# Wide attention with V beside the output bank, squares on GpSimd, and misc reads one step later

**Profiler page.** One profiled execution on the slowest core, in us unless ns is written; L12 is line 12 of the kernel. 1 busy time (PEld: TensorE's weight loads), 2 busy tenths in 40 slices (PEclk: granted clock), 3 DMA queues, 4 the chain that ended last, 5 costly groups with the idle time before them and its releaser, 6 DMA issues.

```text
span 719.6 us, 11842 instructions
## 1 busy us (share of the span) xinstructions
PE 657.9 (91%) x4208; PEld 437.4 (61%) x4208; DVE 444.3 (62%) x1260; ACT 390.6 (54%) x1099; POOL 160.8 (22%) x199
## 2 busy tenths in 40 slices
PE   6999999999989899999787689899999999999996
PEld 3655666676566576576465456565677767844544
DVE  2888686665686767777986357786414355485502
ACT  4765565865765855855653337666444345243311
POOL 1132101143345146246233033200000000000100
PEclk9999999999999999999999789999999999999999
DMA  9200000000000000000000000480000000000000
GB/s 290 83 1 1 0 2 0 1 2 0 1 1 2 1 1 2 0 2 1 1 1 2 1 1 1 140 298 1 1 1 1 1 1 0 1 1 0 5 11 15
DMA packets 12729, 15.78 MB, mean 22 GB/s; under 512 B 2168, under 2 KB 9216, under 8 KB 12288
## 3 DMA queue, kind: packets, MB, share of 16 engines
q1 hardware_dynamic: 12384, 14.88, 6.3%
q10 hardware_dynamic: 288, 0.16, 0.1%
HBM read 14.51 MB, written 0.52 MB: 21 GB/s over the span
## 4 chain that ended last, share of the span: by engine, by line
PE 66%; DVE 18%; ACT 10%; issue 3%; POOL 2%; DMA 0%; POOLq 0%; SPq 0%; DVEq 0%; ACTq 0%
PE ring L832 8%; PE ptb L843 7%; PE ring L906 7%; ACT arena L624 5%; PE obank L971 5%; PE ring L861 5%; PE ptb L959 5%; PE misc L925 4%; DVE arena L1273 4%; PE ring L997 3%; DVE arena L1290 3%; PE misc L890 2%; PE ring L851 2%; PE ring L743 2%; PE obank L987 2%
## 5 line engine op out<-in xcount | busy, mean ns | idle before, releaser
L624 ACT ACTIVATE arena<-ring,arena 128x256 f32<-128x256 f32 x256 | 129.0, 514 | 44.5 <-DVE arena L1273 39.9
L1273 DVE TENSOR_REDUCE arena<-ring 128x4 f32<-128x1024 f32 x56 | 68.5, 1223 | 82.8 <-PE ring L906 82.8
L1251 DVE COPY arena<-ptb 128x512 f32<-128x512 f32 x128 | 81.7, 680 | 1.7 <-PE ptb L959 1.7
L1290 DVE TENSOR_SCALAR arena<-arena 128x256 f32<-128x256 f32 x256 | 79.9, 358 | 0.0
L906 PE MATMUL ring<-arena 64*128 64x256 f32 x512 | 73.8, 406 | 6.4 <-ACT arena L624 6.4
L959 PE MATMUL ptb<-ident,arena 128*128 128x128 f32 x512 | 70.2, 280 | 6.2 <-DVE arena L1251 6.2
L971 PE MATMUL obank<-arena 128*64 128x256 f32 x512 | 69.9, 394 | 4.1 <-ACT arena L597 3.7
L571 ACT ACTIVATE arena<-ring,arena 128x512 f32<-128x512 f32 x64 | 42.4, 688 | 49.7 <-PE ring L832 48.5
L959 PEld LDWEIGHTS ptb<-ident,arena 128*128 128x128 f32 x512 | 56.4, 142 | 20.9 <-issue 19.5
L843 PEld LDWEIGHTS ptb<-arena 128*128 128x128 f32 x512 | 59.1, 192 | 3.9 <-issue 3.3
L906 PEld LDWEIGHTS ring<-arena 64*128 64x128 f32 x512 | 45.4, 188 | 25.6 <-issue 23.1
(11 more groups left out here) (238 smaller groups left out, 1145.6 us busy)
## 6 DMA issues: line engine op xcount, KB each, us to landing
arena<-in_M_w_dram SPq DMA_DIRECT2D x16, 256.0 KB, 4.3
arena<-in_F_h_dram SPq DMA_DIRECT2D x2, 1024.0 KB, 9.0
arena<-in_B_wkv_dram SPq DMA_DIRECT2D x1, 1024.0 KB, 10.1
arena<-in_F_w_dram SPq DMA_DIRECT2D x3, 256.0 KB, 7.1
rows<-in_rows_dram SPq DMA_DIRECT2D x1, 612.0 KB, 8.9
arena<-in_A_wv_dram SPq DMA_DIRECT2D x1, 512.0 KB, 4.8
x_res<-in_x_dram SPq DMA_DIRECT2D x1, 512.0 KB, 8.1
ctx_tok<-in_ctx_dram SPq DMA_DIRECT2D x1, 512.0 KB, 9.2
```

Of the source, the lines that this page charges most:

```text
L624: ins = nc.scalar.activation(probs[g % 4][:, c, h, :], ring[:, ring_at["S", g, h] % RING, c * S:(c + 1) * S], ACT.Exp, bias=negmax[:, i, q ...
L1251: nc.vector.tensor_copy(probsT[g % 2][:, :, :, c * P:(c + 1) * P].rearrange("p h k q -> p (h k) q"), ptb[:, c, :].rearrange("p (k q) -> p ...
L1273: ins = nc.vector.tensor_reduce(dst[:, i1, q1, :, :].rearrange("p c h -> p h c"), ring[:, r:r + 2, :].rearrange("p h (c k) -> p h c k", c= ...
L1290: ins = nc.vector.tensor_scalar(a, a, rsum[:, i, q, k // 2, k % 2:k % 2 + 1], None, ALU.mult)
```

**Starting point.**

- three runs, us: 720.54, 719.05, 720.76 (median 720.54)
- profiled execution, us: 721.37, its span 719.6
- mean granted TensorE clock: 0.986 of full
- busy share: TensorE 91%, VectorE 62%, ScalarE 54%, GpSimd 22%
- wide attention: from 4.5 to about 400 us
- DMA: 15.8 MB, nearly all in the first 30 us and around 450 us

**Reference program.**

```python
x = _layernorm(x + attn(x))        # 16 heads of 64, biases, softmax over 256 keys, projection by Wo (1024 x 128)
x = _layernorm(x + xattn(x, ctx))
# xattn:
xn = layer_norm(x, ln_in_g, ln_in_b);  cn = layer_norm(context, ln_ctx_g, ln_ctx_b)
q = xn @ Wq;  k, v = jnp.split(cn @ Wkv, 2, axis=-1)
k = jnp.concatenate([k, nk], axis=2);  v = jnp.concatenate([v, nv], axis=2)   # one null key and value
q = l2_normalize(q) * q_scale;  k = l2_normalize(k) * k_scale
attn = softmax(q @ k.T * 8.0);  out = layer_norm((attn @ v) @ Wo, ln_out_g, ln_out_b)
```

**Change tried.** It moves and splits work of the wide attention:
- V is projected in eight pieces of 256 columns, one in each step, into obank columns 256 to 511 beside O. ScalarE copies both under one semaphore (`o_free` now counts steps).
- ScalarE no longer squares. GpSimd squares K and Q from the copies in SBUF, one step behind, in pieces of 128x512; VectorE sums each key piece (`ksum`, four pieces). The query squares are summed over partitions by "sq": 8 matmuls of 256 columns with a 0/1 matrix of 32 columns into four 32-row groups of misc, a copy by ScalarE, and one step later "sqT": two transposes and two null matmuls.
- The pair of step s comes behind the scores in TensorE's order, and the misc extras come last in the step; VectorE reads them at the start of its next step, ahead of the minima (until step 63, then as before).
- out is split in halves of four pairs of heads, at s0+8, s0+9 and s0+14, s0+15 (last batch 12, 13), summed by VectorE.
- K moves to s0-12 to s0-9 with three buffers instead of two; the query's scale moves to the copy of the keys; the null key's row is made in four steps; two y buffers.

```diff
-        extras[s0 - 4 + r if bb else (1, 2, 3, 3)[r]].append(("V", bb, r))
-                if cross:
-                    extras[s0 - 10 + r].append(("K", b, r))
+            for r in range(8):
+                v_at[s0 + 1 + r] = (bb, r)
+            if cross:
+                for r in range(4):
+                    extras[s0 - 12 + r].append(("K", b, r))
                     extras[s0 - 8 + r].append(("Q", b, r))
-                    ssq_at[s0 - 6 + r] = (b, r)
+                    dve_extras[s0 - 9 + r].append(("ksum", b, r))
+                    pool_extras[s0 - 5 + r].append(("khat", b, r))
+                pool_extras[s0 - 6].append(("krn", b, 0))
+                extras[s0 - 4].append(("sq", b, 0))
+                extras[s0 - 3].append(("sqT", b, 0))
...
+            for r, at in enumerate((8, 9, 12, 13) if last else (8, 9, 14, 15)):
+                extras[s0 + at].append(("out", bb, r))
...
+                dve_extras[s0 + (16 if last else 17)].append(("norm2", b, 0))
+                dve_extras[s0 + (17 if last else 18)].append(("cnorm", b, 0))
+                extras[s0 + (19, 20, 22, 19)[b]].append(("CX", b, 0))
...
```

ScalarE:

```diff
+                    if 1 <= s - 1 <= NP + TL:
+                        act.wait_ge(o_done, s - 1)
+                        if s - 1 in v_at:
+                            bb, r = v_at[s - 1]
+                            ins = nc.scalar.copy(vtok[bb % 2][:, r % 2, r // 2 * S:(r // 2 + 1) * S], obank[:, S:2 * S])
...
+                            ins = nc.scalar.activation(kT[s % 2][:, :], misc[:, 0:S], ACT.Copy, scale=nqk[:, 0:1])
...
-                            nc.scalar.activation(ksq[:, c * H + hf * 8:c * H + hf * 8 + 8, :].rearrange("p h a -> p (h a)"), src, ACT.Square)
...
-                            nc.scalar.activation(qsq[:, 2 * r:2 * r + 2, :], a, ACT.Square)
...
```

TensorE, behind the scores:

```diff
+                    if 3 <= s < NP:
+                        pair(s)
...
+                    if 1 <= s <= NP + TL:
+                        if s >= 2:
+                            pe.wait_ge(o_free, s - 1)
...
+                        if s in v_at:
...
+                            ins = nc.tensor.matmul(obank[:, S:2 * S], src, (A_wv if bb < B else B_wkv)[:, o:o + S], start=True, stop=True)
                         ins.then_inc(o_done, 1)
...
```

TensorE, last in the step:

```diff
+                        elif kind == "out":
+                            c, half_q = r % 2, r // 2
...
+                            pe.wait_ge(o_free, PAIRS * b + TL + 4 * half_q + 4)
...
+                        elif kind == "sq":
+                            pe.wait_ge(qsq_ready, 4 * (b + 1))
+                            pe.wait_ge(consts_ready, 2)
+                            for t_ in range(2):
+                                for j in range(4):
+                                    ins = nc.tensor.matmul(misc[32 * j:32 * j + 32, 0:S], blk[:, t_, :], qsq[:, 4 * t_ + j, :],
+                                                           start=t_ == 0, stop=t_ == 1, skip_group_check=True)
+                        elif kind == "sqT":
+                            pe.wait_ge(misc_free, misc_at["sq", b, 0] + 1)
+                            pe.wait_ge(null_ready, 1)
...
```

VectorE, behind the copies of the probabilities, and the key sums:

```diff
+                    if 1 <= s <= OVER:
+                        from_misc(s - 1)
...
+                            nc.vector.tensor_reduce(kss[:, o:o + H // 2], ksq[:, r % 2, :, :], AX.X, ALU.add).then_inc(ksum_part, 1)
...
```

GpSimd, first in the step:

```diff
+                    for e in ring_extras.get(s - 1, []):
+                        kind, b, r = e
+                        pool.wait_ge(ring_free, ring_at[e] + 1)
+                        if kind == "K":
+                            if r >= 2 or b >= 1:
+                                pool.wait_ge(ksum_part, 4 * b + r - 1)
+                            else:
+                                pool.wait_ge(null_ready, 1)
+                            k2 = ktok[b % 3][:, r // 2, (r % 2) * 512:(r % 2 + 1) * 512].rearrange("p (h a) -> p h a", a=A)
+                            nc.gpsimd.tensor_tensor(ksq[:, r % 2, :, :], k2, k2, ALU.mult).then_inc(ksq_ready, 1)
+                        else:
+                            if b >= 1 and r == 0:
+                                pool.wait_ge(misc_done, misc_at["sq", b - 1, 0] + 1)
+                            q2 = qT_all[b % 2][:, 2 * r:2 * r + 2, :]
+                            nc.gpsimd.tensor_tensor(qsq[:, 2 * r:2 * r + 2, :], q2, q2, ALU.mult).then_inc(qsq_ready, 1)
...
```

More of the change, by code:

```diff
@@ L134, in decoder @@
         hat = sb("hat", [P, NC, D])
-        y = sb("y", [P, CB, D])
+        ys = [sb("y%d" % i, [P, CB, D]) for i in range(2)]
         y2, xhat = sb("y2", [P, CB, D]), sb("xhat", [P, CB, D])
@@ L215, in decoder @@
         pool_extras = {s: [] for s in range(STEPS)}
-        ssq_at = {}
+        v_at = {}
         for bb in range(2 * B):
             s0, b, cross = PAIRS * bb, bb % B, bb >= B
-            for r in range(4):
-                extras[s0 - 4 + r if bb else (1, 2, 3, 3)[r]].append(("V", bb, r))
-                if cross:
-                    extras[s0 - 10 + r].append(("K", b, r))
-                    extras[s0 - 8 + r].append(("Q", b, r))
-                    ssq_at[s0 - 6 + r] = (b, r)
-            if cross:
[L226 to L240, removed]
@@ L250, in nulls @@
+        extras[11].append(("C", 1, 0))
+        dve_extras[9].append(("null_value", 0, 0))
+        for r, at in enumerate((11, 13, 15, 17)):
+            dve_extras[at].append(("null_key", 0, r))
+        extras[13].append(("NV", 0, 0))
+        misc_extras = {s: [e for e in extras[s] if e[0] not in ("K", "Q")] for s in extras}
+        ring_extras = {s: [e for e in extras[s] if e[0] in ("K", "Q")] for s in extras}
         def nulls(b, q):
-            o = 4 * PAIRS + 4 * q
+            o = 4 * q
@@ new lines, in _ @@
+                        if g >= 0:
+                            bb, q = g // PAIRS, g % PAIRS
+                            pe.wait_ge(pt_free, CB * (g + 1))
+                            for kc in range(CB):
+                                for h in range(2):
+                                    ins = nc.tensor.matmul(obank[h * A:(h + 1) * A, 0:S], vtok[bb % 2][:, kc, (2 * q + h) * A:(2 * q + h + 1) * A],
+                                                           probsT[g % 2][:, h, kc, :], start=kc == 0, stop=kc == CB - 1)
@@ L1028, in _ @@
                 nc.vector.tensor_scalar(cols[:, 0:PAIRS], cols[:, 0:PAIRS], -float(A) ** -0.5, None, ALU.mult).then_inc(consts_ready, 1)
[L1029 to L1031 removed]
+                ch.step(nc.vector.memset(blk[:, :, :], 0.0))
+                for i in range(2):
+                    nc.vector.memset(blk[0:A, i, 2 * i:2 * i + 1], 1.0)
+                    nc.vector.memset(blk[A:P, i, 2 * i + 1:2 * i + 2], 1.0)
                 lns = [0]
```

395 lines of the change are left out of this document (197 added, 198 removed).

**Predicted.** TensorE was taken to bound the kernel. From 719.6 us of span, 26.9 came off in steps 4 to 63, 2 at the start and 3.5 at the end: 687.2, plus 1.8 gives 689.0; range 681 to 707.

**Outcome.** The kernel now needs 3.3% less time.

The changed kernel takes 697.02 us (median of 4 runs, 696.16 to 698.31) against 720.09 for the kernel before (719.05 to 720.76): ratio 0.9674, 95% interval 0.9659 to 0.9689. It is faster by 3.3%. The forecast was 689.0, the range 681 to 707.

A forecast was written before the change was run, and what follows sets the result against it.

The forecast's parts named there:

- Work on TensorE: Steps 4 to 63 of the wide attention: TensorE's pieces sum to 319.0 us after the change, 10.2 less.
- rival 2: TensorE's new pieces dearer: V at 0.63 us each, "sq" up to 3.4; 702 to 711 us in all; chance 0.12.
- Promised starts: Distance between score starts: 4.6 us in self steps with V alone, 5.5 with K or Q; cross steps 4.8 to 4.9.
- four-exponential bound: Cross steps taking four ring banks: scores wait for all four ScalarE exponentials of the step before, 5.85 us a step.
- Waits, 9 forecast: Steps 4 to 63: TensorE's waits fall from 25.7 us to 9.
- VectorE held by GpSimd: 1.5: Part of the remaining waits in steps 4 to 63: GpSimd's products delaying VectorE cost 1.5 us.
- a late free of the misc bank no longer holds the scores: Wide attention: with the pair behind the scores, late misc reads stop delaying the scores; no separate size given.
- Rival 4: Slower: VectorE becomes the chain, GpSimd squares exceeding 0.6 us spare per step; 1.6 us in 25 steps, 729; chance 0.05.
- Rival 1: GpSimd late: squares at 2.35 us, every "sq" and khat late; 698 us in the middle, 706 at worst; chance 0.2.
- Start: Before step 4: V of batch 0 in three 256-column pieces instead of four of 512, 2 us less.
- End: After step 63: half of two late output groups moves to steps 64 and 65; 3.5 us less.
- where TensorE idles: Steps 64 and 65: TensorE is idle there, so the moved output halves fit; part of the 3.5 us gain.

The follow-up runs named there:

- run with the LayerNorm ahead: The changed kernel with GpSimd's LayerNorm work of a step put ahead of the step's ring squares: 692.9 us, against 697.0 for the changed kernel.
- gated run: The changed kernel with one added GpSimd wait: each key scaling waits for VectorE's normalisation of the same step; 692.3 us, against 697.0 for the changed kernel.
- run with the pair in front: The changed kernel with its pair of transposes back ahead of the scores, extras still read one step later: 743.7 us, against 697.0 for the changed kernel.

**Why the prediction was right, and where it was off.**

**The mechanism and the sign** were right: the time came out of the wide attention, out of work and of waits, and the range held the time. The narrower band of 684 to 695, which had the most chance, did not. By the sums below, the stretch lost 11.4 us of work and 11.9 of waits, where 10.2 and 16.7 were forecast. Step by step, in the prediction's order:

- **Work on TensorE.** 319.0 forecast. With the measured pieces in the same sum: 224.3 + V 59 x 0.47 = 27.7 + K and Q 27.5 + halves 27 x 0.89 = 24.0 + sums 4 x (1.0 + 0.57) = 6.3 + small 8 = 317.8. V was under-priced by 2.3 in all, halves over-priced by 3. "sq" was 1.0, by the nearest row as chosen (group mean 385 ns for overlapping records); rival 2's 3.4 did not come.
- **Promised starts.** Self steps 4.64 (4.6 said), 5.50 with K (5.5); a cross step with a query projection 5.28 at s=34, not the 4.8 to 4.9 said, which came only in the run with the LayerNorm ahead (4.81). The four-exponential bound is gone; the group of the scores waits 0.6 us for ScalarE in the whole run, against 6.4 in the earlier trace rows:

```profile
L916 PE MATMUL ring<-arena 64*128 64x256 f32 x512 | 73.5, 406 | 0.8 <-ACT arena L640 0.6
```

- **Waits, 9 forecast, 331.6 - 317.8 = 13.8 measured.** The delay by the LayerNorm of batch 4 came, one step later than said and 2.1 instead of 1.5, and as a hold of VectorE's normalisations, not as a wait for the LayerNorm. "sq" in step 52: 1.5 forecast, 1.46 measured. VectorE's pace in steps 54 to 62: 2.5 forecast; TensorE's recorded waits there are 1.8, of which 1.05 are for VectorE. The failed term is "VectorE held by GpSimd: 1.5": step 53 alone cost 8.77 - 4.51 = 4.3, 1.6 of it by the lower clock.
- **Why that term failed.** I multiplied the holds of before by the number of products (0.2 for each), and took them for slack. Two things were missed. First, products that queue up behind the power come as a burst, in which each holds one operation of a chain that ScalarE and TensorE stand behind: order, not number alone. I had seen the queue (the 5.45 us power and what follows it) and used it only for the lateness of "sq". The gated run shows it: the same products, 4.8 us less. Second, I counted only operations with two inputs. The normalisation (L1339, one input) is held as well, 1.21 instead of 0.35 us. Its group in before (there L1290) had 79.9 us, 358 ns each. In after (count | busy us, mean ns | idle):

```profile
L1339 DVE TENSOR_SCALAR arena<-arena 128x256 f32<-128x256 f32 x256 | 90.7, 399 | 0.0
```

  The work is the same and the group 10.8 us longer; 84.6 in the gated run.
- The Trainium skill's SBUF — State Buffer, Who interferes with whom, names both kinds, a VectorE instruction with two SBUF inputs and one in a 2-port mode, which a tensor_scalar can enter; of the second it says that whoever issues first gets the shared ports for the whole instruction. The trace agrees for the products (0.85 to 1.21 us for operations beside 1.04 us products; in which mode L1339 ran, no trace shows). It does not for the 5.45 us power, beside which both kinds ran in their usual 0.16 and 0.35 us (last section), and there the measurement decides. The prediction weighed only the first kind.
- **The order.** The prediction gave "a late free of the misc bank no longer holds the scores" no price of its own, and the runs don't give one either. They show that with the extras last in the step the pair's place and the late read matter, 14.5 to 47 us. But that danger comes with the new place of the extras: in the kernel before, other work covered it (3.7 us in the step shown). The forecast of the total did not need the price, because the sum was made from the pieces of after and not as before less each gain.
- **Rival 4, VectorE becomes the chain** (729, chance 0.05), names the point at which the new order would turn into a loss, the spare of 0.6 us in a step. Its own price does not follow from it: 1.6 us in each of 25 steps over a spare of 0.6 is 25 us and not 40, so 714. In the run with the pair in front, 43 of the 47 steps with an extra are longer, many by 0.6, and the kernel takes 744; that the scores' 1.06 us of cover is the spare of rival 4 is my reading and not shown.
- **Rival 1, GpSimd late**, holds in part: a square took 1.04 to 1.05 us, at the lower bound and under my 1.2, and yet "sq" and the LayerNorm were late in batch 3, as forecast. That the time (697.0) lies next to the middle of this rival (698) is chance: its condition, squares of 2.35, did not hold, and its late steps are not where most of the time went.
- **Start**: 1.8 less, 2 forecast. Of the four pieces of V there before, I had counted two at the slow clock; the trace has one (11.56, 1.81 us, where the next took 1.12).
- **End: 3.5 less forecast, 1.5 more measured**, the largest miss, 5.0 us. The half that I saw came: the last outputs, 16 records in 3.76 us in the earlier trace rows at a granted clock of 0.50, are now 8 in 1.13 us, and from the first group of narrow scores (L743, now L750) to the fifth the time fell from 33.8 to 29.9. What I did not follow is where the halves went. From the scores of step 63 to the first narrow scores it is now 375.49 - 352.26 = 23.2 us, 17.8 before. Timeline of after:

```profile
365.77 0.71 PE L720 MATMUL misc<-C_wv,xn_all 128*128 128x128 f32 x4 [2.05 <-DVE y L1267]
...
371.55 1.57 PE L931 MATMUL ptb<-ident,arena 128*128 128x128 f32 x8 [1.83 <-DVE arena L1298]
```

  I had written that TensorE idles in steps 64 and 65, so the halves are free. TensorE did idle, but the halves sit in the misc bank, and the narrow V projection has to wait for VectorE's read of it. That read (L1267) stood behind two normalisations of 2.28 us, where two usually take 0.61, beside a GpSimd product and a memset. Timelines of GpSimd and VectorE:

```profile
363.18 0.73 POOL L1508 TENSOR_TENSOR y<-y,x_res 128x256 f32<-128x256 f32 x1
363.85 1.52 POOL L1473 MEMSET arena<- 128x1536 f32 x1
...
363.24 2.28 DVE L1339 TENSOR_SCALAR arena<-arena 128x256 f32<-128x256 f32 x2
365.44 0.27 DVE L1267 COPY y<-misc 128x128 f32<-128x128 f32 x1
```

  Moving the halves a step later did not help, since the transposes then waited for VectorE instead. Whether the memset is what holds it was not tried, and how much of the 5.0 us it makes stays open. The step of the prediction that failed here is "where TensorE idles": the idle engine did not make the halves free, since the bank that they use was not.

**What to carry to other kernels.**

When two pieces share a PSUM bank that another engine drains, put work that needs neither between them: here a pair put directly behind the extras, without the 1.06 us of scores between them, cost 47 us. An engine that is idle 72% of the time can still hold up the chain, if its long instruction collects a queue of products that then run back to back: look at what is queued behind the longest instruction, and gate it to a time in which the other engine reads PSUM. When a run is to undo a change of order, compare its whole order with that of the kernel before: a part left in place makes a third order that neither kernel has. Price the moved piece at its new place, by the bank that it occupies there and not only by the engine that idles.

**What the runs showed of the hardware.**

- GpSimd's 128x512 product held two kinds of VectorE operation from SBUF to SBUF to the product's end: the 128x4 tensor_tensor with two inputs (0.16 us alone, 0.85 to 1.00 beside it) and the 128x256 tensor_scalar with one (0.35 alone, 1.21). It did not hold the reciprocal of 128x4, with one input, which ran inside the product of 295.56 to 296.60, nor VectorE's copies from PSUM (1.28 us for two, alone and beside a product). Timeline of VectorE in after:

```profile
295.62 0.17 DVE L1334 RECIPROCAL arena<-arena 128x4 f32<-128x4 f32 x1
```

- The 5.45 us power on 128x32 doesn't hold VectorE, though it has two SBUF inputs. Timeline of VectorE in after, beside the power that runs from 290.03 to 295.48:

```profile
290.60 0.16 DVE L1348 TENSOR_TENSOR arena<-arena 128x4 f32<-128x4 f32 x1
290.68 0.35 DVE L1339 TENSOR_SCALAR arena<-arena 128x256 f32<-128x256 f32 x1
```

- A wait of TensorE of 2 to 3 us may or may not be followed by a spell at 1.2 GHz, which cost 1.3 to 1.6 us more: after 1.98 us in after the transposes stayed at 1.04 (granted clock 1.00), after 1.98 us in the gated run they took 1.91 (0.50); after 2.57 us 1.75 (0.62). What decides it isn't shown by these runs.
